# Causal zeros written by GpSimd after the exponential, small feed-forward steps on GpSimd, and a new fill and order of work in a two-layer cross-attention kernel

## The diff under test

- In layer 0 `pass_b` adds the mask only to the first `NS` = 17 of 128 query columns of each head (68 instead of 512 columns in a matmul). After the exponential, GpSimd's `affine_select` writes zeros in place over future keys in the other 111 columns of each head (`cut`), and layer 0's `values` waits for it. `pass_a` keeps its whole mask. The exponential buffers become 8 instead of 6.
- `x_scales`, `x_up`, `h_scale` and `norm_ffn` go from VectorE to GpSimd.
- The constants (masks, value biases) lie in `q_in`, the head selector in `k_in`; the tensor and load of `c_in` are gone. The first load of `k_in` takes the context of two sequences instead of one. The load of the ones and those of the weights are issued in another order.
- Value projections of sequences 1 to 3 and layer 1's key projections are put earlier in TensorE's list, two warm-up matmuls go.
- The loops over t on all engines but SyncE are replaced by flat lists, with steps in a new order.

```diff
@@ -48,10 +48,11 @@
+NS = 2 * NC * 2 + 1
-PR = 6
+PR = 8
...
-            sp.dma_start(ki[:, 0:KI_C + KK], k_in[:, 0:KI_C + KK]).then_inc(d_ki, 16)
+            sp.dma_start(ki[:, 0:KI_C + KF * KK], k_in[:, 0:KI_C + KF * KK]).then_inc(d_ki, 16)
             sp.dma_start(x[:, 0:2, :].rearrange("p b d -> p (b d)"), x_in[:, 0:2 * D]).then_inc(d_x0, 16)
-            sp.dma_start(ci[:, :], c_in).then_inc(d_ci, 16)
-            sp.dma_start(ki[:, KI_C + KK:KI_C + B * KK], k_in[:, KI_C + KK:KI_C + B * KK]).then_inc(d_ctx1, 16)
+            sp.dma_start(ki[:, KI_C + KF * KK:KI_C + B * KK], k_in[:, KI_C + KF * KK:KI_C + B * KK]).then_inc(d_ctx1, 16)
...
@@ -317,40 +318,41 @@
-            load_ones()
+            load_ones(1, 2)
+            load_x()
+            load_ones(2, 8)
             load_wo()
-            load_x()
             send_kf(1, 0, 2)
...
 
+            def x_scales(b):
+                if b == 0:
+                    pool.wait_ge(s_ws, 4)
+                if b >= 2:
+                    pool.wait_ge(s_upc, b - 1)
+                    pool.wait_ge(s_th, b - 1)
+                pool.wait_ge(s_xa, b + 1)
+                pool.tensor_scalar(xsc[:, b % 2, 0:2], whalf[:, 0:2], xa[:, b % 2, 1:2], None,
+                                  ALU.mult).then_inc(s_xsc, 1)
+
+            def x_up(b):
+                r = b % 2
+                pool.wait_ge(s_xsc, b + 1)
+                pool.tensor_tensor(xsc[:, r, 2:3], xsc[:, r, 0:1], xsc[:, r, 1:2], ALU.mult).then_inc(s_xs2, 1)
+
+            def h_scale(b):
+                pool.wait_ge(s_ha, b + 1)
+                if b >= 2:
+                    pool.wait_ge(s_x2, b - 1)
+                pool.tensor_scalar(ha[:, b % 2, 3:4], whalf[:, 2:3], ha[:, b % 2, 1:2], None,
+                                  ALU.mult).then_inc(s_hsc, 1)
+
+            def norm_ffn(b):
+                pool.wait_ge(s_frs, b + 1)
+                if b >= 2:
+                    pool.wait_ge(s_xr2, b - 1)
+                    pool.wait_ge(s_xmax, b - 1)
+                pool.tensor_scalar(xr[:, b % 2, :], x[:, b, :], fmv[:, b % 2, 0:1], frs[:, b % 2:b % 2 + 1],
+                                  ALU.subtract, ALU.mult).then_inc(s_xr, 1)
+
             def hidden(b):
 
...
+            def cut(j, g):
+
+                u = G * j + g
+                pool.wait_ge(s_exp, u + 1)
+                p = pt[:, u % PR, :].rearrange("p (i s) -> p i s", i=PER)[:, :, NS:128]
+                pool.affine_select(p, p, pattern=[[0, PER], [1, 128 - NS]], base=NS, channel_multiplier=-1,
+                                   compare_op=ALU.is_ge, fill=0.0).then_inc(s_cut, 1)
 
...
@@ -505,107 +545,195 @@
                                    hsel[:, :].unsqueeze(2).to_broadcast([3 * NP, 2, D]), ALU.mult).then_inc(s_od, 1)
 
 
+            zero_kbd(0)
+            center()
             zero_vx()
-            center()
             rstd(0)
+            identities()
             rstd(1)
-            identities()
-            spread_kp(3)
-            zero_kbd(0)
             hi_q(1)
             split_q(1)
+            spread_kp(3)
+            rstd(2)
             zero_kbd(1)
-            rstd(2)
+            rstd(3)
+            rstd(4)
             hi_q(2)
-            rstd(3)
+            cut(0, 0)
+            cut(0, 1)
             split_q(2)
-            rstd(4)
             hi_q(3)
+            cut(0, 2)
...
-                              maskb[:, :].unsqueeze(1).to_broadcast([KK, PER, 128]), start=True, stop=True,
+                    pe.matmul(psB[0:KK, u % 2, :].rearrange("p (i s) -> p i s", i=PER)[:, :, 0:NS], ibf[0:KK, 0:KK],
+                              maskb[:, 0:NS].unsqueeze(1).to_broadcast([KK, PER, NS]), start=True, stop=True,
                               skip_group_check=True)
                 for i in range(PER):
...
-                pe.wait_ge(s_exp, u + 1)
+                pe.wait_ge(s_cut if ly == 0 else s_exp, u + 1)
                 if g == 0:
...
@@ -1596,129 +2002,388 @@
             warm_up(0, 4)
             project_kf(0, 0)
             project_kf(0, 1)
+            center_q(0)
             project_kf(0, 2)
-            warm_up(1, 2)
-            center_q(0)
             project_kf(0, 3)
             project_q(0)
             project_kf(1, 0)
             project_kf(1, 1)
             project_kf(1, 2)
+            project_kf(1, 3)
+            project_q(1)
             turn_qa(0)
-            project_q(1)
-            project_kf(1, 3)
+            project_k(0, 0)
+            project_v(0)
             pass_a(0, 0)
             pass_a(0, 1)
-            project_k(0, 0)
-            project_v(0)
+            project_v(1)
             turn_qa(1)
             pass_a(0, 2)
+            pass_a(0, 3)
+            project_k(0, 1)
+            project_v(2)
+            project_q(2)
+            turn_m(0)
+            project_v(3)
+            project_k1(0)
             center_q(1)
-            weight_sums()
-            pass_a(0, 3)
-            project_q(2)
-            project_k(0, 1)
+            pass_b(0, 0)
+            pass_b(0, 1)
             pass_a(1, 0)
             pass_a(1, 1)
-            value_bias()
-            turn_m(0)
-            pass_a(1, 2)
-            pass_b(0, 0)
-            pass_b(0, 1)
-            pass_a(1, 3)
-            project_v(1)
+            weight_sums()
             pass_b(0, 2)
             project_q(3)
+            pass_a(1, 2)
+            pass_b(0, 3)
+            pass_a(1, 3)
+            turn_qa(2)
+            project_k1(1)
+            project_q(4)
             turn_m(1)
             values(0, 0)
             values(0, 1)
...
```

More of the change, by code:

```diff
@@ L530, in _ @@
+            cut(1, 2)
+            cut(1, 3)
             rstd_ffn(0)
-            hi_q(5)
-            x_round(0)
-            add_bias(2)
-            rstd(6)
+            norm_ffn(0)
+            add_bias(3)
+            add_bias(4)
+            zero_pairs()
+            cut(2, 0)
+            cut(2, 1)
+            x_round(0)
+            hi_q(5)
+            x_scales(0)
+            cut(2, 2)
+            cut(2, 3)
+            x_up(0)
+            split_q(5)
+            add_bias(5)
             rstd_ffn(1)
-            add_bias(3)
+            norm_ffn(1)
@@ L537, in _ @@
             hidden(0)
-            add_bias(4)
-            split_q(5)
             hi_q(6)
+            x_scales(1)
             x_round(1)
+            x_up(1)
             split_q(6)
-            rstd(7)
-            add_bias(5)
-            rstd_ffn(2)
+            cut(3, 0)
+            cut(3, 1)
+            cut(3, 2)
+            cut(3, 3)
+            rstd_ffn(2)
+            norm_ffn(2)
+            hidden(1)
+            rstd(7)
+            h_scale(0)
+            cut(4, 0)
+            x_round(2)
@@ L546, in _ @@
+            x_scales(2)
+            cut(4, 1)
+            cut(4, 2)
             add_bias(6)
-            add_bias(7)
-            hidden(1)
+            x_up(2)
             hi_q(7)
-            x_round(2)
+            cut(4, 3)
+            rstd(8)
+            hidden(2)
             rstd_ffn(3)
             split_q(7)
-            hidden(2)
-            rstd(8)
+            norm_ffn(3)
+            h_scale(1)
+            cut(5, 0)
+            cut(5, 1)
             x_round(3)
-            add_bias(8)
@@ L557, in _ @@
             hi_q(8)
-            zero_pairs()
+            x_scales(3)
+            cut(5, 2)
             split_q(8)
+            cut(5, 3)
+            h_scale(2)
             rstd_ffn(4)
+            x_up(3)
+            norm_ffn(4)
             rstd(9)
             hidden(3)
+            x_scales(4)
             x_round(4)
+            x_up(4)
+            cut(6, 0)
             rstd(10)
+            cut(6, 1)
             hi_q(9)
+            cut(6, 2)
+            cut(6, 3)
+            h_scale(3)
@@ L566, in _ @@
             split_q(9)
+            hidden(4)
             rstd_ffn(5)
-            hidden(4)
+            norm_ffn(5)
+            cut(7, 0)
             x_round(5)
-            add_bias(9)
-            hi_q(10)
+            h_scale(4)
+            x_scales(5)
+            cut(7, 1)
+            cut(7, 2)
+            cut(7, 3)
+            x_up(5)
+            rstd(11)
+            rstd_ffn(6)
+            hi_q(10)
+            norm_ffn(6)
+            hidden(5)
+            split_q(10)
+            add_bias(7)
@@ L572, in _ @@
+            x_scales(6)
+            x_round(6)
+            add_bias(8)
+            add_bias(9)
+            hi_q(11)
+            h_scale(5)
+            x_up(6)
+            rstd_ffn(7)
+            norm_ffn(7)
+            split_q(11)
+            x_scales(7)
+            rstd(12)
+            x_up(7)
+            x_round(7)
+            hidden(6)
+            hi_q(12)
             add_bias(10)
-            split_q(10)
-            rstd_ffn(6)
-            hidden(5)
             add_bias(11)
-            rstd(11)
@@ L597, in _ @@
             rstd(15)
+            rstd1(0)
+            add_bias(13)
+            hi_xn(0)
             hi_q(15)
```

(308 more changed lines are left out.)

811 lines of the change are left out of this document (539 added, 272 removed).

## What the kernel has to compute

```python
# B = 8 sequences, S = 128 tokens, D = 128, 120 context tokens, 16 heads of 8
x = x + xattn0(layernorm(x), ctx)        # causal: keys after the query masked with -1e30
x = x + ffn0(layernorm(x))               # 128 -> 512 -> 128, SiLU gate
x = x + xattn1(layernorm(x), ctx)        # not masked
x = x + ffn1(layernorm(x))               # erf-GELU, W1 and W2 plus outer products of tokens 1..16

# xattn
scores = einsum('bhqd,bhkd->bhqk', q, k) / sqrt(8)
scores = where(triu(ones, k=1), -1e30, scores)   # layer 0 only
out = einsum('bhqk,bhkd->bhqd', softmax(scores), v) @ Wo.T + bo

# ffn0: every linear map quantises its input per token and its weight per matrix
scale = 127.0 / clip(max(abs(x), axis=-1), 1e-5)
xq = clip(round(x * scale), -128, 127) / scale
wq = clip(round(w / mean(abs(w))), -1, 1) * mean(abs(w))
y = linear(silu(linear(x, gate)) * linear(x, up), down)
```

## Where the time went without the edit

| what | before |
|---|---|
| median of three runs | 155.85 us |
| the profiled execution's own time | 156.1 us |
| its span in the trace | 154.3 us |
| TensorE busy | 135.4 us, 88% |
| VectorE busy | 131.7 us, 85% |
| ScalarE busy | 102.8 us, 67% |
| GpSimd busy | 74.7 us, 48% |
| granted TensorE clock, mean | 0.978 |

### Profiler output for the unedited kernel

The page is one execution under the profiler, slowest core; times in us unless marked ns, Lnnn a source line. Parts: engine busy times, 40 slices in busy tenths (PEclk is TensorE's granted clock), DMA queues, the critical chain, the costliest instruction groups (busy, mean ns, idle before and its releaser), DMA issues.

```text
span 154.3 us, 4572 instructions
## 1 busy us (share of the span) xinstructions
PE 135.4 (88%) x1419; PEld 93.4 (61%) x1427; DVE 131.7 (85%) x407; ACT 102.8 (67%) x233; POOL 74.7 (48%) x145
## 2 busy tenths in 40 slices
PE   6639599999999999999979696979999999799992
PEld 2325266666565656767756464656766665577982
DVE  6758979989999999999999999988899957699761
ACT  3424286645959597979788888877677773654650
POOL 8657514924655325654447345443152371777300
PEclk9965999999999999999999999999999999999999
DMA  5994331010000400000010000000000000000031
GB/s 156 233 222 153 102 105 36 20 32 20 11 21 16 138 2 13 8 13 20 11 30 11 20 17 20 15 16 1 1 5 4 6 4 10 5 4 5 9 101 35
DMA packets 7419, 6.37 MB, mean 41 GB/s; under 512 B 3876, under 2 KB 6500, under 8 KB 7396
## 3 DMA queue, kind: packets, MB, share of 16 engines
q1 hardware_dynamic: 6060, 3.96, 10.2%
q10 hardware_dynamic: 1336, 2.13, 4.5%
HBM read 4.01 MB, written 0.52 MB: 29 GB/s over the span
## 4 chain that ended last, share of the span: by engine, by line
PE 53%; DVE 17%; issue 13%; ACT 6%; DMA 6%; ACTq 2%; POOL 1%; SPq 1%; DVEq 0%; another core or an unknown queue 0%; POOLq 0%
PE psO L1499 7%; PE psB L1482 6%; DMA ki<-k_in 6%; PE psX L1588 5%; PE psA L1462 5%; DVE mxn L1031 5%; PE psB L1579 4%; PE psA L1460 4%; PE psB L1478 3%; PE psX L1384 2%; PE psK L1507 2%; PE psO L1355 2%; ACT th L754 2%; PE psX L1519 2%; PE psX L1513 2%
## 5 line engine op out<-in xcount | busy, mean ns | idle before, releaser
L1031 DVE TENSOR_REDUCE mxn<-psA 128x4 f16<-128x480 f32 x64 | 40.8, 653 | 1.9 <-PE psA L1462 0.9
L727 ACT ACTIVATE pt<-psB 120x512 f32<-120x512 f32 x64 | 37.1, 598 | 6.0 <-PE psB L1482 5.1
L1482 PEld LDWEIGHTS psB<-qs,kbd 100*120 100x120 f16 x256 | 22.6, 133 | 5.8 <-issue 0.8
L1482 PE MATMUL psB<-qs,kbd 100*120 100x128 f16 x256 | 24.7, 220 | 0.2
L1462 PE MATMUL psA<-kbd,qs 100*128 100x480 f16 x64 | 23.7, 375 | 1.3 <-DVE mxn L1031 0.6
L1499 PE MATMUL psO<-pt,vx 120*18 120x128 f32 x512 | 19.9, 276 | 0.0
L424 POOL TENSOR_TENSOR rs<-ve,mhalf 128x1 f32<-128x1 f32 x24 | 13.2, 553 | 5.5 <-DVE ve L937 5.4
L1499 PEld LDWEIGHTS psO<-pt,vx 120*18 120x18 f32 x512 | 11.0, 97 | 8.0 <-issue 3.3
L413 POOL CAST qx<-qf 128x256 f16<-128x256 f32 x15 | 5.9, 395 | 18.7 <-DVE qf L1022 18.7
L1478 PE MATMUL psB<-ci,ibf 120*120 120x512 bf16 x32 | 12.6, 394 | 0.2 <-ACT qs L708 0.2
L733 ACT COPY ov<-psO 128x256 f32<-128x256 f32 x16 | 6.0, 372 | 9.9 <-PE psO L1499 9.9
(11 more groups left out here) (158 smaller groups left out, 317.7 us busy)
## 6 DMA issues: line engine op xcount, KB each, us to landing
wf<-w_ffn ACTq DMA_DIRECT2D x1, 768.0 KB, 10.4
kbd<-kh SPq DMA_DIRECT2D x32, 15.0 KB
wf<-w_ffn SPq DMA_DIRECT2D x1, 512.0 KB, 3.8
ev<-xhl SPq DMA_DIRECT2D x32, 1.5 KB
out<-x SPq DMA_DIRECT2D x8, 64.0 KB, 1.6
ki<-k_in SPq DMA_DIRECT2D x1, 420.0 KB, 8.6
x<-x_in SPq DMA_DIRECT2D x1, 384.0 KB, 12.0
qi<-q_in ACTq DMA_DIRECT2D x1, 384.0 KB, 3.1
```

What stands on the lines that cost most here:

```text
L727: act.activation(pt[:, u % PR, :], psB[0:KK, u % 2, :], ACT.Exp).then_inc(s_exp, 1)
L1031: dve.tensor_reduce(mxn[:, j % 2, g:H:G], psA[:, u % 2, 0:PER * KK].rearrange("p (i k) -> p i k", i=PER), AX.X, ALU.max, negate=True).then ...
L1482: mm = pe.matmul(psB[0:KK, u % 2, i * 128:(i + 1) * 128], kbd[:, i, g, b, :], qs[0:KP, j % QS, g, :], start=ly == 1, stop=True, skip_group ...
```

## Expected

VectorE, with TensorE close behind, bounds the first layer before; GpSimd does after, at about 7.5 us a batch. Batches give 4 to 5 us, fill 1 to 2, second layer and tail about 1: 155.9 - 7.5, about 148.4 us, 80% 142.5 to 154.5.

## On the chip

Change in run time: -6.2%.

The kernel after takes 146.28 us (145.36 to 147.06) against 155.96 us; ratio of the times 0.938, 95% interval 0.932 to 0.945. The profiled execution took 146.81 us and its span is 144.9 us. Ratios here compare fast launches with fast launches of the kernel before made beside each run; these lay near 156.0 us for the kernel after and the first four experiments and near 154.5 us for the last four, so for the last four a difference of times and a difference of ratios can disagree by about 1.5 us.

A forecast was written before the change was run, and what follows sets the result against it.

The forecast's parts named there:

- the place of the pressure: First layer's attention overlapping its quantised feed-forward: VectorE sets the pace, TensorE close behind, and the change relieves both.
- the sum behind the time: Whole kernel: 4 to 5 us from batches, 1 to 2 from early work, about 1 from later order; 7.5 us saved.
- the new order of the steps: Second layer and tail: closer order of the steps gives about 1 us.
- the fill: Start, TensorE working 4.0 of 6 us: values and second-layer key projections move in, worth 1 to 2 us later.
- the fullest stretches: From 65 to 95 us: VectorE busy 29.0 of 30 us, TensorE 26.1, ScalarE 24.9, GpSimd only 15.4.
- The relief of VectorE and TensorE: First layer: 11.0 us off VectorE, 9.5 off TensorE; batch from about 8 to 7.5 us, 4 to 5 us saved.
- the price: GpSimd, first layer: 32 masked passes over 444 elements, 0.6 to 0.9 us each, 3 us a batch.
- The saving per mask matmul: Second mask matmul, 512 to 68 columns: 394 ns falls to 80 to 100 ns; 32 give back 9.5 us of TensorE.
- GpSimd's prices: GpSimd per batch: masked passes 3 us (0.6 to 0.9 us each), four moved steps another 1.2 us.
- GpSimd as the limit: First-layer batch: GpSimd's 4 us become some 8, so about 7.5 us instead of 6.6 the other engines would allow.
- The feared case: Masked pass costs 1.3 us, GpSimd needs over 9.5 us a batch, quantisation waits; about 163 us; slower by over 2%: 0.08.

The follow-up runs named there:

- the first four experiments: Against the kernel after: both reliefs undone 148.87 us, cut undone 146.38, four steps back on VectorE 148.46; against the kernel before: both reliefs in its order 177.85.
- the last four: Kernel after without zeroing 144.13 us, with old packing and loads 147.11; whole mask, VectorE's steps, old order after about 25 us 157.42, after about 94 us 157.99.

## Looking back

### Why the forecast time held while its sum did not

The time was forecast as 148.4 us, between 142.5 and 154.5, faster; 146.28 us was measured, against 155.96 before. The direction and the place of the pressure were right; the sum behind the time was wrong in its main terms, and it came close by luck.

**The main cause is the new order of the steps, which the forecast priced at about 1 us behind the fill.** With the whole mask matmul and all four small steps put back, and only the fill and the new lists kept, the kernel took 148.87 us against 156.0: 7.2 of 9.7 us. Putting the inputs' packing and loads back in the kernel after cost 0.8 us by the times (147.11) and 2.3 us by the ratios to launches of the kernel before. The rest, about 5 to 6 us, is order. The traces of before and of the kernel with the new fill and order alone show where. In attention the lead is 3.7 us at the first exponential, 2.5 us at job 2, 3.6 us at job 10 and 7.3 us at the last exponential. In the feed-forward it is only 0.3 us at the first tanh and 4.2 us at the eighth, since a batch fell from 8.09 to 7.53 us. So the early start of the fill does not by itself carry through; about half of the lead stands at the end of the first layer, and half comes in the second layer's attention from job 10 on. There the old lists need 26.9 us and the new ones 23.2, for nearly the same matmuls; a kernel that is new up to that stretch and old in it needs 26.7 (as a whole it took 157.99 us, since the change of order in the middle stalls it by another 5 us). The forecast looked for the limit in the fullest stretches (VectorE 29.0 of 30 us) and passed over the ones with idle time on every engine: in this stretch the kernel before leaves VectorE idle for 4.1 of 27 us and TensorE for 2.0, and the new order 1.1 and 0.3 of 23.3 us. Which exchanges of steps bring it was not isolated. One of them can be named in the first layer: before, seven of eight `norm_ffn` ran on VectorE while GpSimd's `hidden` (the product of two 128x512 tiles) ran, and took 823 to 1023 ns; in the new order six of eight run apart from it and take 330 to 347.

**The relief of VectorE and TensorE was forecast to bring 4 to 5 us in the first layer and brought 2.6** (148.87 to 146.28). Nearly all of it comes from the four small steps: with them back on VectorE the kernel took 148.46 us. The forecast priced them at the 11.0 us of VectorE's time that they took in the old order. In the new one they take 8.8 us (9.8 with the cut beside them), and about a quarter of that shows in the end. The neighbours are close behind, TensorE at 13.9 and ScalarE at 13.2 of 15 us from 65 to 80 us after the change, which may be why; no run tested it.

**The cut brought nothing.** With the whole mask and no zeroing the kernel took 146.38 us, with both 146.28. The short mask without its zeroing, a kernel that leaves part of the causal zeros out, took 144.13 us, so a saving of about 2 us meets a price of about the same size. In the traces the price is not paid in each batch, as the forecast had it, but once: GpSimd, busy 13.8 of 16 us from 26 to 42 us, starts to round the first quantised tokens at 38.4 instead of 36.7 us, and the first tanh starts at 41.6 us instead of 39.0 with the whole mask or 38.2 with the short one and no zeroing. TensorE's clock, at half from 38.9 to 42.3 us in that one launch, adds to this delay. After that a batch is 7.06 us, against 7.24 us with no cut.

**The saving per mask matmul was mis-sized.** The forecast took 80 to 100 ns for 68 columns and so 9.5 us in all; the records show a median of 198 ns (mean 206) against 381 (mean 394) for 512 columns, 6.0 us in all. It gave no working for its figure, which lets nearly the whole duration shrink with the columns (in proportion they would take 52 ns). The Trainium skill, "TensorE: Matmul & The Clock Gate", section "Single matmul latency", gives (398 + N)/2.4 ns for one bf16 matmul of N columns on the full array at the full clock, which makes, as an estimate, 194 ns for 68 columns and 379 for 512. The trace's records, whose ends are modelled, agree with both. The starts don't depend on that: the next matmul starts 37 ns after a short one and 220 after a long one. Either way 183 ns are saved each, which is what the difference in columns is worth.

**GpSimd's prices were about right and its role half right.** The cut was estimated at 0.6 to 0.9 us and takes 0.612; the four steps at 1.2 us a batch, and they take 1.6. GpSimd does fill up (14.85 of 15 us from 50 to 65 us), but the batch, the distance of two tanh steps, fell to 7.06 us, below the 7.5 forecast with GpSimd as the limit. With the short mask and without the cuts' 19 us on GpSimd the batch is 7.04 us, so GpSimd is not what holds it there.

**The feared case needs the old order.** The forecast's way to a slower kernel was a cut of 1.3 us. The cut stayed at 0.6 us and yet the loss occurred in one experiment: with the cut and the moved steps put into the old lists, each where the old trace shows it ready, the kernel took 177.85 us, more than the 163 that was feared. TensorE's matmuls with the values waited 13.6 us for cuts, GpSimd waited 8.0 us for exponentials that its next cut needed, and TensorE's granted clock was 0.81 from 65 to 110 us. A step that waits in a list that runs in its order holds up everything behind it, whatever its own duration. The Trainium skill, "PSUM — Partial Sum Buffer", section "Engine vs sequencer instructions", calls the queues of ScalarE, VectorE and GpSimd strict FIFO; the waits in this trace fit it.

So the total was close by luck: one term too large (4 to 5 for 2.6 us) stood beside one much too small (2 to 3 for 7.2 us of fill, loads and order).

### What to carry to other kernels

Where several engines are 85 to 95% busy, look in the stretches where all of them idle a little before shifting work between them: a new fill and order of the same steps gave 7.2 us here, about 9 us of work taken from the busiest engine 2.2 to 2.5 us, and 6 us taken from the second busiest nothing net. The same shifts in the old order made the kernel 22 us slower. Work that goes to an idle engine in the middle of a chain is priced by where it stands in that engine's list, first of all at the start of a stage, where steps that release the next stage must come before it. Check also which steps of two engines lengthen each other: an order that keeps them apart makes the work itself shorter. A shorter matmul saved 183 ns for 444 columns here, not the share of its recorded duration.

### What was not expected of the hardware

- A matmul of 68 columns is recorded with 198 ns (median), one of 512 columns with 381 ns; the next one starts after 37 and 220 ns.
- TensorE's busy time fell from 24.98 to 22.98 us for nearly the same matmuls (340 and 338, records of 90.6 and 89.0 us in sum) when they followed each other more closely, at a granted clock of 1.00 in both kernels. A TensorE that shows 93% busy (24.98 of 27.0 us) could still take more work.
- `norm_ffn`, one input of 128x128 with two per-token scalars, took between 346 and 1023 ns on VectorE in the kernel before. The long ones are those during which GpSimd's `hidden`, of two inputs of 128x512, was running, and they ended 82 to 86 ns after it; with the new order and the same step on VectorE, two of eight were long (995 and 1026 ns) instead of seven. `hidden` itself kept its 1.27 us. On GpSimd `norm_ffn` takes 805 ns. What the two engines contend for was not isolated.
